# A fused Mamba-style mixer and FFN block: own product accumulated on the carried-in part, and a new order of the steps

### What is the reference?

```python
xn = layernorm(x)                                   # (4, 256, 512)
zxbcdt = xn @ in_proj_w.T                           # gate z, x, B, C, dt
x, B, C = silu(conv4(xBC) + conv_b)                 # causal, 4 taps
dt = softplus(dt + dt_bias); A = -exp(A_log)
y = scan(x * dt, A * dt, B, C)                      # 128 heads of 64, 8 groups, state 128
y = (y + D * x) * silu(z)
y = y * rsqrt(mean_of_group(y * y) + 1e-5) * norm_w
s = y @ out_proj_w.T
g = silu(((silu(xn @ gate_w.T) * (xn @ up_w.T)) @ down_w.T))   # ternary weights times scales
out = x + s * g
```

### Which lines change?

The carried-in part and the own part share one PSUM bank: VectorE scales the carried-in part, adds D x to it, and the own product accumulates on top, one step later than before. The bank so freed (`p_t_prev`) takes the transposes of x of the earlier tokens. The gate is multiplied straight from that bank into `y`. B (not C) of groups 1 to 7 is projected by three split passes. The FFN starts at step 2 instead of step 1, and its up scale is applied when its hidden tile is split, per partition, instead of as a row. Half of the decay exponents move from ScalarE to VectorE (all of them for group 1), the steps of every engine are ordered anew, and the last unit gets banks and an order of its own.

```diff
-FFN_FROM = 1
+FFN_FROM = 2
 def is_split(n):
-    return ITEMS[n][0] != "bc"
+    return ITEMS[n] != ("bc", 0, 0)
+def exponents_by_vector(g, half):
+    return half == 1 or g == 1
...
-        pt = ps("p_t")
-        pyo, pyp = ps("p_y_own"), ps("p_y_prev")
+        pt, pv = ps("p_t"), ps("p_t_prev")
+        py = ps("p_y")
+        bhi = sb("b_hi", [P, KH * P], F32R)
...
+                def exponents(g):
+                    dve.wait_ge(cum_in[g % 2], 16 * ((g + 1) // 2))
+                    for h in range(0 if exponents_by_vector(g, 0) else HPU, HPG):
+                        at = g * HPG + h
+                        last = dve.tensor_scalar(lm[g % 2][:, h, :], lm[g % 2][:, h, :], cum[:, at:at + 1], 0.0,
+                                                 ALU.subtract, ALU.min)
+                    last.then_inc(under_dve, 1)
...
-                def add_own(u):
-                    dve.tensor_tensor(y[u % 2][:, :], pyo[:, :], dx[:, :], ALU.add).then_inc(y_sum, 1)
-                def add_prev(u):
-                    dve.tensor_tensor(dst, pyp[:, :], dst, ALU.add).then_inc(y_whole, 1)
+                def add_skip(u):
+                    dve.wait_ge(y_scaled, u + 1)
+                    dve.wait_ge(dx_done, u + 1)
+                    dve.tensor_tensor(y_bank(u)[:, :], y_bank(u)[:, :], dx[:, :], ALU.add).then_inc(y_skip, 1)
                 def gated(u):
-                    dve.wait_ge(y_whole, u + 1)
+                    dve.wait_ge(yo_mm, u + 1)
                     dve.wait_ge(gate_silu, u + 1)
-                    dve.tensor_tensor(dst, pg[:, :], dst, ALU.mult).then_inc(y_done, 1)
+                    dve.tensor_tensor(y[u % 2][:, :], y_bank(u)[:, :], y[u % 2][:, :], ALU.mult).then_inc(y_done, 1)
...
                 def project_bc(g):
+                            if g > 0 and t == 0:
+                                lo = lo_ring[at % NRING]
+                                for m, (w, a) in enumerate(((bhi, xh), (bhi, xl), (lo, xh))):
+                                    pe.matmul(pbc[:, 0:T], w[:, ks], a[:, k, :], start=k == 0 and m == 0,
+                                              stop=k == KH - 1 and m == 2)
...
                 def x_transposes(u, tokens):
-                    elif tokens is prev:
-                        pe.wait_ge(x_silu, 2 * u + 2)
-                        after(pe, yl_done, u)
-                    else:
-                        pe.wait_ge(xsp_done, u + 1)
+                    pe.wait_ge(x_silu, 2 * u + 2)
+                    if tokens is prev:
+                        after(pe, xsp_done, u)
+                    else:
+                        after(pe, dx_done, u)
+                        after(pe, yl_done, min(u, UNITS - 2))
...
                 def from_own(u):
-                    after(pe, y_sum, u)
+                    pe.wait_ge(y_skip, u + 1)
-                            last = pe.matmul(pyo[half, hs], lm[u // 2 % 2][:, u % 2 * HPU + h, half], xso[:, hs],
-                                             start=True, stop=True)
+                            last = pe.matmul(y_bank(u)[half, hs], lm[u // 2 % 2][:, u % 2 * HPU + h, half], x_own(u)[:, hs],
+                                             start=False, stop=True, skip_group_check=True)
...
                     if s % 2 == 0:
                         project_bc(a // 2)
                         project(a, 0)
+                        from_own(c)
+                        project(a, 1)
                         y_transposes(c)
                         gate(b)
-                        project(a, 1)
                         x_transposes(b, prev)
+                        x_transposes(b, own)
                         put_out(c)
-                        x_transposes(b, own)
                         from_prev(b)
                         ffn(s - FFN_FROM)
-                        from_own(b)
...
+                x_transposes(u, prev)
+                x_transposes(u, own)
+                ffn(UNITS - FFN_FROM)
+                gate(u)
+                from_own(v)
+                from_prev(u)
+                y_transposes(v)
+                ffn(UNITS + 1 - FFN_FROM)
+                from_own(u)
+                put_half(v, 0)
+                last_y_transposes()
+                put_half(v, 1)
+                put_half(u, 0)
+                put_half(u, 1)
```

More of the change, by code:

```diff
@@ L60 @@
 COL_NW = COL_CB + G * 10
-COL_DT = COL_NW + UNITS * UT
+COL_US = COL_NW + UNITS * UT
+COL_DT = COL_US + FT
 NCOLS = COL_DT + 3
@@ L96, in is_split, with in_ring @@
 def is_split(n):
+    return ITEMS[n] != ("bc", 0, 0)
+def in_ring(n):
     return ITEMS[n][0] != "bc"
 SPLIT = [n for n in range(NITEMS) if is_split(n)]
-PLACE = {n: i for i, n in enumerate(SPLIT)}
+RING = [n for n in SPLIT if in_ring(n)]
+PLACE = {n: i for i, n in enumerate(RING)}
 def lo_by_vector(n):
@@ L136, in build @@
 def build(nc, x_in, w_items, dt_w, param_cols, d_in,
-          gate_t, up_t, down_t, gate_s, up_s, down_s, out):
+          gate_t, up_t, down_t, gate_s, down_s, out):
     with ExitStack() as keep:
@@ L361, in _ @@
                             weights(n)
+                    for n in ahead:
+                        weights(n)
                     if s % 2 == 0:
[L363 to L366, removed]
-                    else:
[L368 to L375, removed]
+                        if 2 <= (s - FFN_FROM + 2) // 2 < FPROJ // 2:
+                            gate_scale((s - FFN_FROM + 2) // 2)
+                    elif 2 <= (s + 1) // 2 < G:
+                        decay_rows((s + 1) // 2)
                 ahead = step_items(UNITS + 1)
@@ L456, in _ @@
                 low(14)
-                for s in range(2, UNITS - 1):
+                ffn_load(2)
+                for s in range(2, UNITS + 1):
                     c = s - 2
@@ L467, in _ @@
                         y_rstd(c // 2)
-                        for n in ahead[2:5]:
+                        ffn_loads(s)
+                        for n in ahead[2:7]:
                             low(n)
[L470 to L484, removed]
+                y_rstd(G - 1)
             @block.scalar
@@ L492, in high @@
                     act.wait_ge(*loaded(n))
[L493 to L496, removed]
+                    if not in_ring(n):
+                        act.wait_ge(bc_mm, ITEMS[n][1])
+                    elif PLACE[n] >= NSPLIT:
+                        act.wait_ge(*used(RING[PLACE[n] - NSPLIT]))
+                    cs = slice(0, split_width(n))
+                    act.activation(hi_of(n)[:, cs], raw(n)[:, cs], ACT.Copy).then_inc(hi_act, 1)
                 def first_tap(m):
@@ L560, in first_exponents, with decays @@
                     last.then_inc(under, 1)
[L562 to L569, removed]
-                    else:
-                        act.wait_ge(under, 2)
-                    part = lm[0][:, half * HPU:(half + 1) * HPU, :]
-                    act.activation(part, part, ACT.Exp, scale=1.0 if half else -1.0).then_inc(decay, 1)
+                def decays(g, half):
+                    if exponents_by_vector(g, half):
+                        act.wait_ge(under_dve, 2 + g)
+                    else:
+                        act.wait_ge(under, 1 + max(g, 1))
+                    part = lm[g % 2][:, half * HPU:(half + 1) * HPU, :]
+                    act.activation(part, part, ACT.Exp, scale=1.0 if exponents_by_vector(g, half) else -1.0).then_inc(decay, 1)
                 def squares(u):
@@ L590, in ffn_high @@
                         n = ffn_tiles(j)
-                        act.activation(hh[:, 0:n, :], pbc[:, 0:n * P].rearrange("p (a b) -> p a b", a=n),
-                                       ACT.Copy).then_inc(f_hi, 1)
+                        for t in range(n):
+                            at = j * UT + t
+                            last = act.activation(hh[:, t, :], pbc[:, t * P:(t + 1) * P], ACT.Copy, scale=us[:, at:at + 1])
+                        last.then_inc(f_hi, 1)
                 def ffn_gate():
@@ L649, in _ @@
                 start_decays()
-                first_decays(0)
-                first_tap(block_of(0, 1))
-                first_decays(1)
+                decays(0, 0)
+                decays(0, 1)
+                high(7)
+                first_tap(block_of(1, 0))
+                high(8)
+                high(9)
                 silu_conv(0)
                 silu_conv(block_of(0, 0))
-                high(7)
-                first_tap(block_of(1, 0))
                 silu_conv(block_of(0, 1))
-                high(9)
                 first_tap(block_of(1, 1))
+                gate(0)
+                high(10)
                 silu_conv(block_of(1, 0))
-                high(10)
-                gate(0)
                 high(11)
+                first_tap(BLOCKS)
+                silu_conv(block_of(1, 1))
                 high(12)
-                ffn_silu(0)
-                ffn_high(0)
-                exponents(1)
+                first_tap(block_of(2, 0))
                 high(13)
```

(104 more changed lines are left out.)

336 lines of the change are left out of this document (138 added, 198 removed).

### Where does the old version spend its time?

One profiled execution on the slowest core, in us unless ns is written; L12 is line 12 of the kernel. 1 busy time (PEld: TensorE's weight loads), 2 busy tenths in 40 slices (PEclk: granted clock), 3 DMA queues, 4 the chain that ended last, 5 costly groups with the idle time before them and its releaser, 6 DMA issues.

```text
span 317.9 us, 7676 instructions; the slowest of 8 cores (315.0 to 317.9 us)
## 1 busy us (share of the span) xinstructions
PE 298.8 (94%) x2256; PEld 260.4 (82%) x2256; DVE 252.3 (79%) x528; ACT 261.7 (82%) x490; POOL 244.1 (77%) x131
## 2 busy tenths in 40 slices
PE   5798899999999999999999999998999989997994
PEld 5698778897888879897898879897897969896683
DVE  3569697979969798788969795777969785779985
ACT  2377669999989799879979799888979899899361
POOL 3556348995999489993999669992999759997750
PEclk9699999999999999999999999999999999999999
DMA  7999999999997999989999997869854996400001
GB/s 170 324 345 338 244 245 329 289 369 335 303 321 265 226 326 241 367 216 322 319 292 299 274 319 231 240 180 310 280 185 148 274 313 238 149 8 0 3 0 35
DMA packets 20200, 76.89 MB, mean 242 GB/s; under 512 B 2240, under 2 KB 3904, under 8 KB 18880
## 3 DMA queue, kind: packets, MB, share of 16 engines
q1 hardware_dynamic: 18288, 65.32, 66.9%
q0 software_dynamic: 1728, 11.01, 11.2%
q10 hardware_dynamic: 144, 0.07, 0.1%
HBM read 76.06 MB, written 0.33 MB: 240 GB/s over the span
## 4 chain that ended last, share of the span: by engine, by line
PE 68%; ACT 16%; issue 7%; DVE 6%; DMA 1%; ACTq 1%; POOL 0%; DVEq 0%; POOLq 0%
PE p_x L1120 23%; PE p_o L1152 10%; PE p_bc L1103 6%; PE p_g L1138 6%; PE p_y_own L1233 4%; ACT w_hi L496 4%; PE p_y_prev L1222 3%; PE p_t L1191 3%; PE p_bc L1251 3%; ACT L517 2%; ACT y_hi L525 2%; PE p_t L1198 2%; ACT x_conv L517 2%; DVE x_conv L763 2%; ACT x_conv L508 1%
## 5 line engine op out<-in xcount | busy, mean ns | idle before, releaser
L394 POOL TENSOR_TENSOR w_lo<-w_raw,w_hi 128x1024 fp32r<-128x1024 f32 (+1 forms) x95 | 228.7, 2431 | 58.6 <-ACT w_hi L496 58.1
L496 ACT ACTIVATE w_hi<-w_raw 128x1024 fp32r<-128x1024 f32 (+1 forms) x95 | 96.2, 1051 | 3.4 <-DMA w_raw<-in_dt_w 3.4
L763 DVE SCALAR_TENSOR_TENSOR x_conv<-p_x,param_cols,x_conv 128x255 f32<-128x255 f32 (+2 forms) x192 | 77.6, 472 | 6.5 <-ACT x_conv L508 6.3
L1120 PE MATMUL p_x<-xn_hi,w_hi 128*128 128x256 f32 x256 | 74.0, 289 | 0.9 <-DVE x_conv L763 0.9
L1120 PE MATMUL p_x<-xn_hi,w_lo 128*128 128x256 f32 x256 | 72.5, 283 | 0.0
L1120 PE MATMUL p_x<-xn_lo,w_hi 128*128 128x256 f32 x256 | 72.4, 283 | 0.0
L1120 PEld LDWEIGHTS p_x<-xn_hi,w_hi 128*128 128x128 f32 x256 | 49.0, 191 | 1.8 <-issue 1.1
L1120 PEld LDWEIGHTS p_x<-xn_lo,w_hi 128*128 128x128 f32 x256 | 49.0, 191 | 0.3
L1120 PEld LDWEIGHTS p_x<-xn_hi,w_lo 128*128 128x128 f32 x256 | 48.9, 191 | 0.0
L508 ACT ACTIVATE x_conv<-p_x,param_cols 128x256 f32<-128x256 f32 x64 | 32.6, 564 | 11.5 <-PE p_x L1120 9.9
L547 ACT ACTIVATE decay<-decay,dt_by_token 128x128 f32<-128x128 f32 x112 | 33.5, 392 | 0.0
(11 more groups left out here) (170 smaller groups left out, 573.7 us busy)
## 6 DMA issues: line engine op xcount, KB each, us to landing
w_raw<-in_w_items SPq DMA_DIRECT2D x104, 512.0 KB, 11.0
decay<-cum_rows_dram SPq DMA_DIRECT2D x7, 1024.0 KB, 8.9
ffn_w<-in_gate_t POOLq DMA_DIRECT2D x4, 896.0 KB, 9.9
ffn_w<-in_up_t POOLq DMA_DIRECT2D x4, 896.0 KB, 10.3
ffn_w<-in_down_t POOLq DMA_DIRECT2D x3, 1024.0 KB, 8.9
ffn_scale<-in_gate_s SPq DMA_DIRECT2D x4, 224.0 KB, 16.2
ffn_scale<-in_up_s SPq DMA_DIRECT2D x4, 224.0 KB, 6.3
x_tok<-in_x SPq DMA_DIRECT2D x2, 256.0 KB, 3.6
```

The costliest lines, as they stand in the source:

```text
L394: pool.tensor_tensor(lo_ring[n % NRING][:, cs], raw(n), whi[PLACE[n] % NSPLIT][:, cs].bitcast(F32), ALU.subtract).then_inc(lo_pool, 1)
L496: act.activation(whi[PLACE[n] % NSPLIT][:, cs], raw(n), ACT.Copy).then_inc(hi_act, 1)
L763: dve.scalar_tensor_tensor(dst[:, s:], src[:, 0:n - s], cw[:, col, TAPS - 1 - s:TAPS - s], dst[:, s:], ALU.mult, ALU.add).then_inc(taps, 1)
L1120: last = pe.matmul(bank[:, t * T:(t + 1) * T], w[:, ks], a[:, k, :], start=k == 0 and m == 0, stop=k == KH - 1 and m == 2)
```

### How long did it take before?

| | |
|---|---|
| median of the timed runs | 319.89 us |
| profiled execution: own time / span | 319.44 us / 317.9 us (cores 315.0 to 317.9) |
| TensorE busy | 298.8 us (94%), x2256 |
| ScalarE busy | 261.7 us (82%) |
| VectorE busy | 252.3 us (79%) |
| GpSimd busy | 244.1 us (77%) |
| DMA | 76.89 MB, mean 242 GB/s |
| `w_lo` by GpSimd, 128x1024 | x95, mean 2431 ns |
| `w_hi` by ScalarE, 128x1024 | x95, mean 1051 ns |
| chain of waits by engine | PE 68%, ACT 16%, issue 7%, DVE 6% |

### What was predicted before the run?

TensorE was taken to bound the kernel, busy 298.8 of 317.9 us. Terms 2.0 + 3.5 + 1.2 + 0.7 - 0.5 = 6.9 us off 319.9 gave 313.0 us, range 307 to 319.

### What happened to the run time?

Slower: a run takes 28.2% more time than it did.

The changed kernel takes 410.17 us (median of 11 runs) against 320.02 us for the kernel before in the same series: 1.2817 times, 95% interval 1.2776 to 1.2858. It is slower by 90 us. Medians in us are of all executions and ratios of the fast ones alone, which matters where many were slowed by a lower clock on some cores (load ahead of an idle place: 395.0 and 396.7 us in its fast ones against a median of 399.7; loads and exponents undone: 384.7 us in its one against 394.7). The profiled execution has a span of 408.3 us, and its cores lie between 403.9 and 408.3 us.

A forecast was written before the change was run, and what follows sets the result against it.

The forecast's parts named there:

- these should stay off the path: GpSimd's and ScalarE's seven added half-width instructions each, and decay exponents moved to VectorE: counted as costing no time.
- The rival of the forecast: Own product waits on VectorE's scaling and skip addition, 0.6 us late per unit: about 325 us; slower by over 2%: 0.07.
- The split B projection: Wide half of B/C projection, seven groups: twelve split matmuls replace four fp32 ones, saving 0.3 us a group, 2.0 us.
- The waits for `x_dt_prev` before the x transposes: Second x transposes no longer wait for VectorE's read of the first: 3.5 us counted of 5.1 us in five waits.
- the 0.7 us before the own product: TensorE's wait ahead of the own product in the last unit should go, saving 0.7 us.
- The last wait for `y_lo`: Last unit: products of the unit before, placed between transposes and output products, cover this wait, saving 1.2 us.
- The 0.5 us for the FFN's later start: FFN one step later moves about 1.7 us of TensorE work from the start towards the end: 0.5 us net cost.

The follow-up runs named there:

- load ahead of an idle place: Changed kernel with GpSimd's odd-step FFN weight load issued before the first two subtractions instead of behind the reciprocal root: 399.69 us, 1.2379 times the kernel before.
- loads and exponents undone: Changed kernel with GpSimd's FFN weight loads back in their earlier place and decay exponents of groups 1 to 7 back on ScalarE: 394.74 us.

### Why was the prediction wrong?

The forecast was 313 us, with 7% for slower; the kernel takes 410 us.

**The main cause.** While GpSimd subtracts weight parts that it reads from SBUF, VectorE's product of decay and Gram matrix (two SBUF operands) and its exponents (SBUF to SBUF) stand still. The change cost 90 us by this: the 16 products went from 32.9 to 94.2 us, four of them taking 16.3 to 17.5 us where one alone takes 1.21 us, and the exponents that it moved to VectorE took 40.7 us where they take 13.2 us alone. Together 102.3 us of standing still against 13.5 us before, 88.8 us more for 90 us of time. With GpSimd's subtractions replaced by sets that read nothing (which leaves out the weights' low part), the whole rest of the change in place, the kernel took 318.1 us (0.9938 times the kernel before, 0.9904 to 0.9973) and the products 19.4 us; VectorE as a whole was busy 243.2 us instead of 340.9, 97.7 us less, and these two groups alone account for 97.8 us of that. That run also shortens GpSimd's instruction, from about 2.4 to 0.97 us, so by its time alone it does not separate the reading from the load on GpSimd. But TensorE never waited for a low part in the changed kernel (GpSimd ends one of its waits, 2.7 us for a constant at the start, as in the kernel before), and a product that began while a set was under way took 1.21 us all the same. And with the subtractions as they were, and only orders and the engine of the exponents changed, the time went between 351 and 417 us, and followed the standing still: 35.8 us of it at 351 us, 83.5 at 391, 87.2 at 400, 94.8 at 407 and 103.2 at 415, with one exception, named under what stays open. With FFN weight loads issued ahead of a place where GpSimd idles and the exponents back on ScalarE, the eight cores ran from 333.5 to 349.5 us and their products took from 39.4 to 55.2 us, in the same order.

**The step that failed: "these should stay off the path".** The forecast counted the work added to GpSimd and taken from and given to VectorE, and put their price at nothing without a reason beyond that; by the busy shares of before, 77% and 79%, there was room. The wait of one for the other is inside the busy time and in no list of waits: it shows only as an instruction that lasts longer than its shortest instance, 3.77 us against 1.21 us, and it was there in the trace before. The new order made three meetings out of it. The FFN weight load came to stand directly ahead of the odd steps' row of seven subtractions, and that row let VectorE in nowhere; the even steps' product went from near the head of its step to the end, beside the even row; and half of the exponents went to VectorE as eight small instructions a set. In the kernel before, the load's move alone cost 5.1% (4.5 to 5.7%), 335.3 us.

**TensorE's clock.** It was not in the sum. A stop of 15 us was followed by a projection of 24 matmuls in 4.96 us, at a granted clock of 0.57, instead of 2.9 to 3.1 us at 1.00; the mean granted clock was 0.868 against 0.99 to 1.00. With the sets in place of the subtractions the clock was 0.99 again, so this is a consequence, but one with a price: against that kernel, with the same 2,292 matmuls, TensorE of the changed kernel idled 68.3 us more and was busy 22.9 us more, together the 91.2 us by which its span is longer.

**The rival of the forecast**, the own product waiting for the scaling and the skip addition in each of 14 units, named the place where TensorE would wait but not why. TensorE did wait there, 58.1 us in seven waits, because VectorE had come out of a long product; without the subtractions that wait was 0.8 us, once.

**The terms of the sum**, read where nothing stands still (GpSimd setting instead of subtracting). The split B projection: a block of 1.43 + 0.90 = 2.33 us against 2.64 us, the 0.3 us a group that was forecast. The waits for `x_dt_prev` before the x transposes, counted as 3.5 us, are gone from the list, and so is the 0.7 us before the own product. The last wait for `y_lo`, which the new tail was to cover for 1.2 us, is still there with 1.1 us; it only moved ahead of the output products of the unit before. New waits came for them: 2.4 us for the gated product ahead of transposes of y, 0.8 us for the skip addition and 0.7 us for `x_dt_prev` ahead of the carried-in product; and TensorE was busy 302.0 us where the kernel before has 298.8. The 0.5 us for the FFN's later start was not measured by itself. In all 2 us were won, not 6.9. The kernel before was not run with sets in place of subtractions, so these 2 us hold between unlike kernels; the rest of the change may be worth a little less.

**What stays open.** Why a row that follows a load on GpSimd shuts VectorE out, and one that follows an idle moment does not, is not shown; only that it did, at 1,166 of 1,169 boundaries against 13 of 1,277. Nor does this account for the changed kernel with the FFN weight loads where they were before and the exponents back on ScalarE: it took 394.7 us with 67.0 us of standing still, which is 12 to 20 us above the other variants of the changed order once the standing still is taken off. And in the kernel before with the load's move alone, only 16 of 31 us of added standing still came out as time.

### What carries over to other kernels?

Compare the mean of a VectorE group with its shortest instance before reordering: where they differ and GpSimd is at work on SBUF, VectorE's two-operand and SBUF-to-SBUF instructions wait inside their busy time, and a new order on either engine can multiply it. Keep such instructions away from long unbroken rows of GpSimd work, prefer one large one to eight small ones (that follows from the waits by piece; one large one was not run), and do not put a GpSimd DMA issue directly ahead of a row. When an experiment shortens the instruction it aims at and the time stays, add up everything on that engine that touches the same resource before dropping the theory.

### What did the runs show of the hardware?

- One VectorE product of 128x1024 waited through seven GpSimd subtractions of 2.4 us without getting in between any two: 17.5 us for 1.21 us of work.
- A GpSimd set of 0.1 us between two subtractions let nothing in (414.6 us, products up to 17.6 us).
- Small instructions pay per piece: eight exponents of 128x128 took 12.06 us beside a row that let VectorE in after each subtraction, five of them waiting about 2.4 us each, and 1.65 us beside none.
- GpSimd sets of 0.97 us, which read nothing, left all 16 products at 1.21 us. The exponents did wait for them: 17.7 us for eight sets of eight, against 13.2 us alone, a single one taking 0.9 to 1.1 us instead of 0.27 where it waited.
- A stop of TensorE of 15 us was followed by 5 us at a granted clock of 0.57, and 24 matmuls took 4.96 us instead of 2.9.
